# Cross attention with query heads side by side, maximum items around the sums, and no loop

### What is the reference?

```python
def _mha(x, y, wq, wk, wv, li1_w, li1_b, ..., causal):
    xn = _ln(x, lnx_g, lnx_b)
    yn = _ln(y, lny_g, lny_b)
    q = jnp.einsum('bsc,hcd->bhsd', xn, wq)
    k = jnp.einsum('btc,hcd->bhtd', yn, wk)
    v = jnp.einsum('btc,hcd->bhtd', yn, wv)
    a = jax.nn.softmax(jnp.einsum('bhsd,bhtd->bhst', q, k) * D ** (-0.5), axis=-1)
    o = jnp.einsum('bhst,bhtd->bhsd', a, v)
    o = o.transpose(0, 2, 1, 3).reshape(x.shape[0], x.shape[1], H * D)
    x_out = x + o @ li1_w + li1_b
    ...
```

### Which lines change?

- A new item "both" (two per pair of contexts) replaces "query" for all pairs but the first. It computes one head into partitions 0 to 63 of a bank and another head, eight further on, into partitions 64 to 127, with 64 weight columns each. ScalarE and VectorE write the high and low parts to a buffer of their own, and eight DMA transfers per pair place them in both halves of `q_hi` and `q_lo`.
- The long and short items stand one ahead of and one behind the sums of the even tiles, with single ones between. The rest items stand alone, after the scores of tiles 3 and 7; the rows item moves from tile 11 to tile 12. VectorE's means and variances move from tiles 1 and 4 to tiles 2 and 6.
- The hardware loops over the passes become straight code on all engines.
- From the third context on, ScalarE copies the turned context out of its banks; VectorE waits for it and passes the bank on.

```diff
+        behind = flat[:, size * (4 + HB):size * (4 + HB) + HS].bitcast(F16).rearrange("p (v b n) -> p v b n", v=2, b=2)
+        self.new_hi, self.new_lo = behind[:, 0, :, :], behind[:, 1, :, :]
...
+        both = [("both", k) for k in range(2)]
         score = []
         for q in range(2):
-            score += [("long", k) for k in range(4 * q, 4 * q + 4)] + [("short", 4 * q), ("short", 4 * q + 2), ("rest", q)]
+            score += [("long", k) for k in range(4 * q, 4 * q + 4)] + [("short", 4 * q), ("short", 4 * q + 2)]
+        rest = [("rest", q) for q in range(2)]
...
+        first = turn + query + score[:6] + rest[:1] + [("turn2", 0), ("turn2", 1)] + rest[1:] + score[6:] + rows
...
             if ahead1:
-                for j, (m, late) in enumerate(((1, 0), (1, 0), (1, 1), (1, 0), (2, 0), (1, 0), (1, 0), (1, 0), (1, 0), (1, 0), (2, 0))):
-                    n = sum(len(t) for t in before + behind)
-                    before[j] += score[n:n + m]
-                    behind[j] += score[n + m:n + m + late]
-                assert sum(len(t) for t in before + behind) == len(score)
-                before[11] += rows
+                at = iter(score)
+                for j in (0, 1, 2, 4, 6, 8, 10) if i % 2 else (0, 2, 4, 6, 8, 9, 10):
+                    before[j].append(next(at))
+                    if j in (2, 4, 6, 8, 10):
+                        behind[j].append(next(at))
+                before[3] += rest[:1]
+                before[7] += rest[1:]
+                before[12] += rows
             if ahead2:
                 if i % 2 == 0:
-                    behind[10] += turn + query[:1]
-                    before[12] += query[1:3]
-                    behind[12] += query[3:]
-                else:
-                    before[12] += turn
+                    before[1].append(both[0])
+                    before[5].append(both[1])
+                before[12] += turn
...
+                def place_queries(n, slot):
+
+                    sp.wait_ge(queries_ready, n + 1)
+                    for new, q in ((new_hi, q_hi), (new_lo, q_lo)):
+                        for r in range(2):
+                            for u in range(2):
+                                sp.dma_start(q[CY * u:CY * u + CY, slot:slot + 2, 512 * r:512 * r + 512], new[CY * r:CY * r + CY, :, :]).then_inc(queries_in, 16)
...
                         if not (last and i >= HB - 2):
                             context.load(sp, g * HB + (i + 2), slot_of(i + 2))
+                            if i % 2 == 0:
+                                place_queries(g * (HB // 2) + i // 2, slot_of(i + 2))
                         if not (last and i == HB - 1):
...
-                with pool.Fori(1, PASSES - 1) as g:
+                for g in range(1, PASSES - 1):
...
                     dve.wait_ge(ring_filled, ring.base + (n + slots(item)))
+                    if kind == "turn" and x >= 2:
+                        dve.wait_ge(turn_copied, 2 * (x - 2) + (item[1] + 1))
+                        dve.sem_inc(ring_done, 1)
+                        return
...
+                    elif kind == "both":
+
+                        dve.wait_ge(hi_done, ring.queries + 1)
+                        ring.queries += 1
+                        last = nc.vector.tensor_tensor(part_of(new_lo, item[1]), bank.rearrange("p (b n) -> p b n", b=2),
+                                                       part_of(new_hi, item[1]), ALU.subtract)
...
+                    if kind == "both" and item[1] == 1:
+                        dve.wait_ge(ring_done, ring.base + (n + 1))
+                        dve.sem_inc(queries_ready, 1)
...
+                def handle(ring, item, x, i):
+
+                    ahead = 2 if item[0] in ("turn", "both") else 1
+                    if item[0] == "rows":
+                        maxima(ring, x + 1)
+                    take(ring, item, x + ahead, slot_of(i + ahead))
...
-                            for item in early + late:
-                                if item[0] == "rows":
-                                    take(ring, item, x + 1, slot_of(i + 1))
-                                elif item[0] in ("turn", "query"):
-                                    take(ring, item, x + 2, slot_of(i + 2))
-                                else:
-                                    take(ring, item, x + 1, slot_of(i + 1))
-                                if item == score[-1]:
-                                    maxima(ring, x + 1)
-                            if ahead2 and j == 1:
+                            for item in early:
+                                handle(ring, item, x, i)
+                            if ahead2 and j == 2:
                                 context.means(dve, x + 2, slot_of(i + 2))
-                            if ahead2 and j == 4:
+                            if ahead2 and j == 6:
                                 context.variances(dve, x + 2)
+                            for item in late:
+                                handle(ring, item, x, i)
...
+                def high_both(n, base, k, m):
+
+                    act.wait_ge(ring_filled, base + (n + 1))
+                    if m:
+                        act.wait_ge(queries_in, 128 * m)
+                    act.copy(part_of(new_hi, k), ps[:, RING + n % 3, :].rearrange("p (b n) -> p b n", b=2)).then_inc(hi_done, 1)
+
+                def turned_out(n, base, k, slot):
+
+                    act.wait_ge(ring_filled, base + (n + 1))
+                    m = (P * 8, P * (TJ - 8))[k]
+                    act.copy(ctx_T[:, slot, P * 8 * k:P * 8 * k + m], ps[:, RING + n % 3, :].bitcast(F16)[:, 0:m]).then_inc(turn_copied, 1)
...
-                                if item[0] == "query":
-                                    high(n, ring.base, item[1], slot_of(i + 2))
+                                if item[0] == "turn":
+                                    turned_out(n, ring.base, item[1], slot_of(i + 2))
+                                if item[0] == "both":
+                                    high_both(n, ring.base, item[1], g * (HB // 2) + i // 2)
...
+                    elif kind == "both":
+                        for q in range(4):
+                            for r in range(2):
+                                last = nc.tensor.matmul(bank[CY * r:CY * r + CY, :].rearrange("p (b q s) -> p q b s", b=2, q=4)[:, q, :, :],
+                                                        w["query_fold"][:, 8 * r + 4 * item[1] + q, 0, :],
+                                                        w["xqT"][:, x * S:x * S + 2 * S].rearrange("p (b s) -> p b s", b=2), start=True, stop=True)
...
-                    n = 2 if item[0] in ("turn", "query") else 1
+                    n = 2 if item[0] in ("turn", "both") else 1
...
                             scores(x, i, j)
+                            if i % 2 == 1 and j == 0 and early:
+                                pe.wait_ge(queries_in, (g * (HB // 2) + (i + 1) // 2) * 128)
                             for item in early:
...
-                with pe.Fori(0, PASSES - 1) as g:
+                for g in range(0, PASSES - 1):
```

More of the change, by code:

```diff
@@ L937, in cross_attention @@
         max_rows = sb("max_rows", [H // 2, P], F16)
+        new_hi, new_lo = context.new_hi, context.new_lo
         expd = sb("expd", [P, HELD, HS])
@@ L940, in cross_attention @@
         ring_filled, ring_done, hi_done = sem("ring_filled"), sem("ring_done"), sem("hi_done")
+        turn_copied = sem("turn_copied")
+        queries_ready, queries_in = sem("queries_ready"), sem("queries_in")
         max_ready, rows_ready, rows_in = sem("max_ready"), sem("rows_ready"), sem("rows_in")
@@ L959, in cross_attention @@
         query = [("query", k) for k in range(4)]
+        both = [("both", k) for k in range(2)]
         score = []
         for q in range(2):
-            score += [("long", k) for k in range(4 * q, 4 * q + 4)] + [("short", 4 * q), ("short", 4 * q + 2), ("rest", q)]
+            score += [("long", k) for k in range(4 * q, 4 * q + 4)] + [("short", 4 * q), ("short", 4 * q + 2)]
+        rest = [("rest", q) for q in range(2)]
         slots = lambda item: 2 if item[0] in ("long", "short") else 1
         rows = [("rows",)]
-        first = turn + query + score[:6] + [("turn2", 0), ("turn2", 1)] + score[6:] + rows
+        first = turn + query + score[:6] + rest[:1] + [("turn2", 0), ("turn2", 1)] + rest[1:] + score[6:] + rows
         def schedule(i, last):
@@ L972, in schedule @@
             if ahead1:
-                for j, (m, late) in enumerate(((1, 0), (1, 0), (1, 1), (1, 0), (2, 0), (1, 0), (1, 0), (1, 0), (1, 0), (1, 0), (2, 0))):
-                    n = sum(len(t) for t in before + behind)
-                    before[j] += score[n:n + m]
-                    behind[j] += score[n + m:n + m + late]
-                assert sum(len(t) for t in before + behind) == len(score)
-                before[11] += rows
+                at = iter(score)
```

(29 more changed lines are left out.)

### What does the profiler show before the change?

One profiled execution on the slowest core, in us unless ns is written; L12 is line 12 of the kernel. 1 busy time (PEld: TensorE's weight loads), 2 busy tenths in 40 slices (PEclk: granted clock), 3 DMA queues, 4 the chain that ended last, 5 costly groups with the idle time before them and its releaser, 6 DMA issues. The chain is left out here.

```text
span 1736.6 us, 28078 instructions
## 1 busy us (share of the span) xinstructions
PE 1512.9 (87%) x10425; PEld 727.2 (42%) x10425; DVE 1125.0 (65%) x2190; ACT 701.4 (40%) x839; POOL 522.1 (30%) x419
## 2 busy tenths in 40 slices
PE   4687875499999999999999999999999976889879
PEld 3345544233333333433433333333433343464747
DVE  7767785688657656666666566576575147667574
ACT  1444442044444444444444444444444410432334
POOL 5112223234524324224224234234231013313030
PEclk9898887599999999999999999999999998999899
DMA  6000000200000000000000000000000000000000
GB/s 119 1 1 1 0 1 20 64 11 11 10 21 11 10 21 11 10 21 11 11 20 11 20 11 11 21 11 10 23 10 1 11 7 6 1 1 13 7 0 13
DMA packets 36100, 24.81 MB, mean 14 GB/s; under 512 B 19208, under 2 KB 31120, under 8 KB 35984
## 3 DMA queue, kind: packets, MB, share of 16 engines
q1 hardware_dynamic: 34096, 23.09, 5.3%
q10 hardware_dynamic: 1888, 0.01, 0.1%
HBM read 21.65 MB, written 1.05 MB: 13 GB/s over the span
## 5 line engine op out<-in xcount | busy, mean ns | idle before, releaser
L1223 ACT ACTIVATE cross_expd<-banks 128x1024 f32<-128x1024 f32 x384 | 392.3, 1025 | 382.8 <-PE banks L1310 370.9
L1327 PE MATMUL banks<-cross_expd,keys 128*64 128x512 f32 (+1 forms) x1664 | 399.5, 604 | 5.3 <-PE banks L1259 4.0
L1310 PE MATMUL banks<-cross_q_hi,cross_ctx_T 64*128 64x512 f16 x1536 | 294.7, 380 | 12.8 <-issue 8.4
L1310 PE MATMUL banks<-cross_q_lo,cross_ctx_T 64*128 64x512 f16 x1536 | 292.9, 378 | 0.0
L1101 DVE TENSOR_REDUCE cross_part_max<-banks 128x1 f32<-128x512 f32 x256 | 175.4, 685 | 143.3 <-PE banks L1273 142.9
L882 POOL TENSOR_TENSOR keys<-keys,context_mean 128x832 f32<-128x832 f32 x32 | 51.7, 1616 | 543.0 <-DVE context_mean L910 543.0
L1102 DVE TENSOR_REDUCE cross_part_max<-banks 128x1 f32<-128x512 f32 x256 | 174.1, 680 | 0.0
L1327 PEld LDWEIGHTS banks<-cross_expd,keys 128*64 128x64 f32 (+1 forms) x1664 | 102.9, 136 | 165.0 <-issue 123.1
L1273 PE MATMUL banks<-cross_ctx_T,cross_q_hi 64*128 64x512 f16 (+1 forms) x1024 | 151.1, 333 | 14.9 <-DVE cross_part_max L1101 9.1
L1310 PEld LDWEIGHTS banks<-cross_q_hi,cross_ctx_T 64*128 64x128 f16 x1536 | 74.9, 94 | 184.8 <-issue 118.2
L1106 DVE TENSOR_REDUCE cross_part_max<-banks 128x2 f32<-128x512 f32 x128 | 87.6, 685 | 51.1 <-PE banks L1273 50.7
(11 more groups left out here) (246 smaller groups left out, 2195.0 us busy)
## 6 DMA issues: line engine op xcount, KB each, us to landing
keys<-in_ctx SPq DMA_DIRECT2D x32, 384.0 KB
prep_x<-in_x SPq DMA_DIRECT2D x4, 256.0 KB, 4.4
li_a<-in_L_xattn_a_li_w SPq DMA_DIRECT2D x4, 256.0 KB, 4.4
attended<-in_L_ffn_expert_w SPq DMA_DIRECT2D x1, 1024.0 KB, 8.0
cross_q_hi<-cross_max_rows SPq DMA_DIRECT2D x64, 2.0 KB
fin_x<-in_x SPq DMA_DIRECT2D x4, 256.0 KB, 3.0
out_x<-fin_acc SPq DMA_DIRECT2D x4, 256.0 KB, 2.3
keys<-in_ctx SPq DMA_DIRECT2D x32, 16.2 KB
```

The costliest lines, as they stand in the source:

```text
L1223: act.activation(expd[:, e:e + 2, 512 * (j % 2):512 * (j % 2) + 512], two, ACT.Exp, scale=SCORE_SCALE / QUERY_SCALE).then_inc(exp_done, 1)
L1310: last = nc.tensor.matmul(ps[:, SCORE + 2 * k + r, :], ctx_T[rows, slot_of(i), at:at + P], q[rows, slot_of(i), 512 * half:512 * half + 512 ...
L1327: last = nc.tensor.matmul(ps[CY * half:CY * half + CY, SUM, :], ctx_n[0:m, slot_of(i), j, :], expd[0:m, k, 512 * half:512 * half + 512], s ...
```

### What were the times without the change?

| | |
|---|---|
| median of three runs | 1737.97 us |
| the profiled execution's own time | 1738.36 us |
| its span in the profile | 1736.6 us |
| TensorE matmul busy | 1512.9 us (87%) |
| VectorE busy | 1125.0 us (65%) |
| ScalarE busy | 701.4 us (40%) |
| GpSimd busy | 522.1 us (30%) |
| TensorE busy in 580 to 620 us | 37.80 of 40 us, granted clock 1.00 |
| TensorE busy in 1260 to 1300 us | 39.07 of 40 us, granted clock 1.00 |

### Did it help?

The kernel now needs 4.0% less time.

The kernel after took 1667.88 us (median of four runs, 1666.59 to 1668.39), the kernel before 1737.34 us in the same series: ratio 0.9599, 95% interval 0.9583 to 0.9616, 69.5 us less. The forecast was 1690 us, 1672 to 1712.

The account below looks back on a forecast made before the run. The prediction took TensorE, busy 38 to 39 of every 40 us, to bound the cross attention. Queries 31, maximum items 12 and loop 8, minus 3 for new waits, made 48 us less: 1690 us, range 1672 to 1712.

Parts of the forecast that it names:

- Queries: Cross attention, TensorE: 64-column query passes alternating between array halves take 0.065 us less each, 15 pairs x 32, 31 us less.
- Places of the maximum items: Cross attention, TensorE: the two rest items per context, behind a score tile of their own, no longer wait 0.2 us; 12 us less.
- Margin behind the sums: Items on both sides of two sums have 0.97 us between them; their bank is reduced in 0.685 us, fitting narrowly.
- way to a slower kernel: VectorE falls behind by 0.685 us at five late items in each of 31 contexts: 106 us more, 1796 us; slower 0.04.
- Straight code: Loop on TensorE: six returns cost 8.4 us of "issue"; straight code should give 8 us back.
- ScalarE's copies: Turned contexts: ScalarE's copies free VectorE of 0.69 us and more per context, but VectorE isn't the limit; worth nothing.
- New waits: Cross attention: ScalarE's copies ahead of the next exponentials, the queries' way through DMA and uneven banks cost 3 us more.

### Why the time fell by more than forecast

The main cause of the 69.5 us: TensorE, which sets the pace of the cross attention, was rid of two things, half of its work for the queries (28 us) and waits for VectorE (28 to 30 us); the straight code gave 9 us. More than forecast came from the waits alone, which the forecast had priced at 12 us.

- **Queries, 31 us forecast: held.** With the old 128-column queries put back the kernel took 1695.62 us, 27.7 us more than the changed one. A pass fell from 0.135 to 0.068 us of busy time: passes with 64 weight columns, into the two halves of the array, start in pairs, in the median 0.007 us apart, and TensorE's steps between query passes were 28.6 us shorter than with the old queries.
- **Places of the maximum items, 12 us forecast: the step that failed.** The forecast priced them by the idle time that the trace writes beside TensorE (0.2 us, 58 times, before the rest items) and gave the long and short items around the sums nothing. The places alone, made in the kernel before, gave 29.7 us; undone in the kernel after, they cost 28.2 us. The reason was VectorE. It was 65% busy over the span, but it worked 9.9 us with hardly a gap from 807.15 to 817.03 us, because a two-bank item came after every tile's scores: TensorE needed 1.08 us for a tile and an item, VectorE 1.20 us for two banks, with 2.4 us of means and variances in between. TensorE was held to VectorE's pace there, and VectorE idled at other times (3.46 us just before that stretch).
- **What the idle time left out.** In the trace the wait was a step of 0.30 us to a long or short item instead of 0.21 us, with no idle time beside it, and a step of 0.47 us to a rest item instead of 0.11 us, with 0.20 us beside it. Reductions of a quarter of the columns show how much of this was VectorE's: the kernel before took 1686.41 us with them, 54 us less, only 9 of its 341 items behind scores started late, not 216, and its steps to items were 50 us shorter (22.8 us of it before rest items). In the changed kernel the same cut took only 23 us off the steps to items. So the new places had removed some 27 us of waits, which agrees with the 28 to 30 us; and between the two kernels, both with short reductions, 45 us were left of the 70.
- The Trainium skill, page "Perfetto Trace Analysis", section "Tensor Engine Instruction (MATMUL, LD_WEIGHTS)", says that the end of a matmul in the profile is estimated, not observed. This case's rows fit that: matmuls drawn 0.38 us long follow each other every 0.22 us, and the drawn tail covers a late start of 0.1 us.
- The Trainium skill, page "TensorEngine Tiling (Array Packing)", section "PSUM Bottleneck", says that tiling speeds up TensorE but not the emptying of PSUM. This case agrees in kind: with 64-row matmuls in pairs, every 0.22 us, VectorE's 1.20 us for two banks was longer than TensorE's 1.08 us.
- **Margin behind the sums, called narrow in the forecast: it fits, but with more room, and the gain was overlooked.** The forecast put four sum passes (0.97 us) between the item ahead of the sums and the one behind them, against a reduction of 0.685 us. Two tiles have eight passes, and the items started 2.29 us apart, well over VectorE's 1.20 us for two banks. The forecast's way to a slower kernel, five items per context each waiting for a reduction behind the sums, did not occur: with short reductions the 155 steps from sums to items shrank by only some 3 us in all.
- **Straight code, 8 us: held.** Alone it gave 8.8 us (ratio 0.9944, 0.9925 to 0.9964), about the 8.4 us of visible "issue". In its trace the cross attention itself became 14.8 us shorter and the rest of the kernel 6.5 us longer, so the size of the term is less sure than the match suggests.
- **ScalarE's copies, nothing: held.** With VectorE copying the turned contexts the kernel took 1668.51 us. The copies stand at tile 12, away from the crowded stretch.
- **New waits, 3 us: about 7 us.** TensorE's waits for the maxima that it transposes, which now stand one tile later, rose from one, of 1.7 us, to four, of 6.2 us in all. Those for the DMA that brings the transposed maxima rose from one, of 3.1 us, to four, of 5.5 us in all. No wait for the queries' DMA is written beside TensorE. With the old places put back in the changed kernel they were 1.7 and 3.0 us again, so this price is already within the 28 us of the places.

The parts undone or done alone make 27.7 + 28.2 + 8.8 = 65 of the 69.5 us; the rest is within their intervals. In the traces of the same three runs the cross attention differs by 26.9 + 27.5 + 14.8 = 69.2 of its 70.8 us. Moving only the rest items to behind the sums of their tile gave nothing (ratio 1.0021), although the waits that the forecast counted were gone: the variances then stood behind them on VectorE and delayed the next item. With means and variances ahead of the items behind the sums it gave about 1% (ratio 0.9905). So what each place is worth alone depends on VectorE's order, and the worths don't add.

VectorE holds TensorE up after the change too: with short reductions the changed kernel took 1641.13 us, 27 us less, and its cross attention was 24.0 us shorter. The waits on VectorE that the trace of the changed kernel writes beside TensorE, 16.6 us in all, lie between 330 and 460 us, in the first contexts. Behind them none is written up to 1300 us, yet 67 of the 81 items that start late lie there. Spreading VectorE's comparisons for the expert weights over more contexts gained nothing (1668.53 us, ratio 0.9572, against 0.9571 without it); better places were not tried.

### What carries over to other kernels?

An engine that is 65% busy can be the limit in bursts: compare, stretch by stretch, the time that the producer needs between two items with the time that the consumer needs for one. Where the leading engine shows no idle time, measure its steps from start to start; a step longer than the undisturbed one is a wait. Put the consumer's other work where the producer is busy with something else, and check its order before moving one item: a wait that is removed in one place can return at the next item.

### What was not expected of the hardware?

- Waits of about 0.1 us leave no idle time in TensorE's rows: of the 50 us that the short reductions took from the steps to items of the kernel before, 17.9 us stood there as idle time within the stage (12.7 us before rest items, 5.2 us before long and short items).
- A loop's return cost TensorE 1.4 us on average (8.4 us for six), and 1.2 and 2.5 us in two other kernels with the same loop (7.2 and 14.7 us for six).
- fp32 passes that stream 128 columns follow each other every 0.055 us on average (24.8 us for 450 steps) where they alternate between the two 64-column halves of the array, and every 0.120 us (52.2 us for 435 steps) with 128 weight columns.
